# Silu through Tanh with a copied gate, and score pairs of the first batch one per step

**Trace summary.** One profiled execution on the slowest core, in us unless ns is written; L12 is line 12 of the kernel. 1 busy time (PEld: TensorE's weight loads), 2 busy tenths in 40 slices (PEclk: granted clock), 3 DMA queues, 4 the chain that ended last, 5 costly groups with the idle time before them and its releaser, 6 DMA issues. The chain is left out here.

```text
span 765.4 us, 13118 instructions
## 1 busy us (share of the span) xinstructions
PE 689.3 (90%) x4626; PEld 538.3 (70%) x4626; DVE 436.0 (57%) x951; ACT 280.3 (37%) x639; POOL 190.9 (25%) x226
## 2 busy tenths in 40 slices
PE   8789987888999999998999998889888999999992
PEld 6346664565676888887898797645555788888882
DVE  1233477668763545564555466345662377777777
ACT  4013553965615451371362252204344422222220
POOL 4011011212311431350241142230011124334421
PEclk9888998999999999999999999999998999999997
DMA  6995820001220001010020020553320001211201
GB/s 195 196 306 156 209 43 1 2 2 42 83 76 1 29 11 36 14 34 27 1 79 0 0 43 1 125 166 68 77 66 2 1 22 41 62 41 41 56 5 55
DMA packets 36750, 46.23 MB, mean 60 GB/s; under 512 B 4192, under 2 KB 28640, under 8 KB 36704
## 3 DMA queue, kind: packets, MB, share of 16 engines
q1 hardware_dynamic: 36192, 45.49, 22.1%
q10 hardware_dynamic: 512, 0.13, 0.1%
HBM read 31.78 MB, written 13.63 MB: 59 GB/s over the span
## 5 line engine op out<-in xcount | busy, mean ns | idle before, releaser
L1670 DVE TENSOR_REDUCE nmx<-pS 128x4 f32<-128x1024 f32 (+1 forms) x48 | 58.8, 1224 | 95.6 <-PE pS L537 95.6
L1380 ACT ACTIVATE pbuf<-pTO 128x1024 f32<-128x1024 f32 x48 | 49.1, 1023 | 106.6 <-PE pTO L557 106.6
L1217 POOL TENSOR_TENSOR pbuf<-pbuf,rinv 128x512 f32<-128x512 f32 x48 | 49.9, 1040 | 149.3 <-DVE rinv L1713 149.3
L1370 ACT ACTIVATE pbuf<-pS,nmax 128x128 f32<-128x128 f32 (+1 forms) x128 | 52.3, 417 | 91.7 <-DVE nmax L1707 91.5
L1223 POOL TENSOR_TENSOR rstd<-veps,mhalf 128x2 f32<-128x2 f32 x24 | 17.2, 718 | 193.7 <-DVE veps L1735 193.7
L1503 ACT ACTIVATE sg<-pS 128x512 f32<-128x512 f32 x34 | 20.3, 597 | 103.9 <-PE pTO L790 52.7
L988 PEld LDWEIGHTS pG<-wr,hid 128*128 128x128 f32 x408 | 53.3, 191 | 5.0 <-issue 2.5
L988 PE MATMUL pG<-wr,hid 128*128 128x256 f32 x408 | 54.4, 283 | 2.2 <-DVE X L2073 2.2
L2073 DVE SCALAR_TENSOR_TENSOR X<-pG,cwe,X 128x256 f32<-128x256 f32 x136 | 56.2, 476 | 0.0
L940 PE MATMUL pG<-stk,qr 128*128 128x512 f32 x192 | 51.5, 407 | 2.2 <-DVE X L1995 2.2
L790 PE MATMUL pS<-XTr,wr 128*128 128x512 f32 x204 | 53.4, 397 | 0.0
(11 more groups left out here) (206 smaller groups left out, 1446.5 us busy)
## 6 DMA issues: line engine op xcount, KB each, us to landing
stk<-qk_stacks SPq DMA_DIRECT2D x64, 192.0 KB, 4.4
wqkv<-in_wexp SPq DMA_DIRECT2D x17, 384.0 KB, 3.1
qk_stacks<-kr SPq DMA_DIRECT2D x8, 512.0 KB, 3.1
qk_stacks<-qr SPq DMA_DIRECT2D x8, 512.0 KB, 5.3
ww<-in_wwide SPq DMA_DIRECT2D x8, 512.0 KB, 3.7
qk_stacks<-kr SPq DMA_DIRECT2D x8, 256.0 KB, 2.2
qk_stacks<-qr SPq DMA_DIRECT2D x8, 256.0 KB, 3.8
X<-in_x SPq DMA_DIRECT2D x4, 256.0 KB, 2.9
```

The source lines that it names most:

```text
L1217: pool.tensor_tensor(v, v, rinv[:, u % N_P, 0:n].unsqueeze(2).broadcast_to(list(v.shape)), ALU.mult).then_inc(normed.sem, 1)
L1370: e = act.activation(dst[:, h, :], src[:, h, :], ACT.Exp, bias=nmax[:, u % N_P, h:h + 1], accum_out=rsum[:, u % N_P, h:h + 1])
L1380: act.activation(pexp[:, n % N_E, :, :], pTT[:, :, :], ACT.Exp).then_inc(n_exp.sem, 1)
L1670: dve.reduce_max(dst, pSS[:, :, :].rearrange("p e (h k) -> p e h k", h=4 if kind == "first" else 2), AX.X, negate=True).then_inc(n_max.sem, 1)
```

**Old kernel.**

| what | value |
|---|---|
| time, median of 3 runs | 768.24 us (762.0 to 773.78) |
| time of the profiled execution | 767.29 us |
| its span | 765.4 us |
| mean granted TensorE clock | 0.968 of full |
| TensorE matmuls busy | 689.3 us, 90% of the span |
| VectorE busy | 436.0 us, 57% |
| ScalarE busy | 280.3 us, 37% |
| GpSimd busy | 190.9 us, 25% |

**Task.**

```python
# block 2, for every batch of 256 rows
s  = 127.0 / max(abs(rms_norm(x)))
xq = clip(round(s * rms_norm(x)), -128, 127) / s
g  = silu(xq @ sign(W_g).T)          # 1024 columns
u  = xq @ sign(W_u).T
y  = (g * u) @ sign(W_d).T
# blocks 0 and 4
attn = softmax(where(causal, -inf, q @ k.T * scale)) ; out = (attn @ v) @ Wout.T
```

**Modification.** Silu(g) is computed as half of g times (1 + tanh(g/2)): ScalarE makes the Tanh and copies the gate out of its bank, VectorE adds one and multiplies by the gate, and a second VectorE instruction multiplies by the up result with a scale that holds the half and both quantisation scales. The scores of the first batch in each stream come one pair per step, those of the other batches two steps sooner than before, and the turned scores and all that hangs on them stand two steps sooner.

```diff
--- before.py
+++ after.py
@@ -51,7 +51,7 @@
 UW = 12
 N_P, N_PT = 4, 3
 N_E = 4
-T_LAG = 13
+T_LAG = 11
 SH = T_LAG + 2
 TAIL = SH - 2
 EARLY = (0, 3, 15, 27)
@@ -162,8 +162,10 @@
         frs = sb("frs", [P, 2])
         amax = sb("amax", [P, 2])
         fsc = sb("fsc", [P, 2])
-        finv = sb("finv", [P, 2])
+        fhalf = sb("fhalf", [P, 2])
+        fcube = sb("fcube", [P, 2])
         sg = sb("sg", [P, 2, 512])
+        gate = sb("gate", [P, 2, 512])
         pr = sb("pr", [P, 2, 512])
         prT = sb("prT", [P, 2, 512])
 
@@ -272,6 +274,7 @@
         signs = sem("signs")
         f_gate = sem("f_gate_done")
         f_silu = sem("f_gate_read")
+        f_half = sem("f_gate_times_one_plus_tanh")
         f_part = sem("f_down_part_done")
         f_added = sem("f_down_added")
         f_step = sem("f_step")
@@ -412,6 +415,13 @@
             if 0 <= s < B * UN and s % 2 == 0:
                 return s // UN, s % UN // 2
             return None
+
+        def score_pair(sub, s):
+
+            if 0 <= s < PAIRS:
+                return 0, s
+            at = pair(sub, s + 2)
+            return at if at is not None and at[0] > 0 else None
 
         def f_unit(o, at):
 
@@ -812,7 +822,7 @@
                     if o == 5:
                         project_values(sub, b)
                     for half in range(2):
-                        if o == 6 * half + 7:
+                        if o == 6 * half + 5:
                             turn_max(sub, b, half)
                         if o == T_LAG + 6 * half + 9:
                             turn_out(sub, b, half)
@@ -849,7 +859,7 @@
 
             def stream(sub, start):
                 for s in range(start, STEPS_END[sub]):
-                    at = pair(sub, s)
+                    at = score_pair(sub, s)
                     if at is not None:
                         if sub == 0 and s == 0:
                             pe.wait_ge(consts, 10)
@@ -1094,7 +1104,7 @@
                         store_keys(4, b, 1, k4_out)
                     for b, o in tasks(sub, s):
                         for half in range(2):
-                            if o == 6 * half - 5 and b >= 2:
+                            if o == 6 * half - 7 and b >= 2:
                                 load_stacks(sub, b, half)
 
             def load_group_qk(g):
@@ -1476,10 +1486,10 @@
                 if k is not None:
                     v = 4 * b + k
                     if v >= 2:
-                        result(act, "up", (v - 2) // 4, (v - 2) % 4)
+                        act.wait_ge(f_half, v - 1)
                     act.wait_ge(f_gate, v + 1)
-                    act.activation(sg[:, k % 2, :], pS[0], ACT.Silu,
-                                   scale=finv[:, k // 2:k // 2 + 1]).then_inc(f_silu, 1)
+                    act.activation(sg[:, k % 2, :], pS[0], ACT.Tanh, scale=fhalf[:, k // 2:k // 2 + 1])
+                    act.activation(gate[:, k % 2, :], pS[0], ACT.Copy).then_inc(f_silu, 1)
                 k = f_unit(o, 40)
                 if k is not None:
                     if 4 * b + k >= 2:
@@ -1520,7 +1530,7 @@
                     second_keys(KEYS_AT.index(s - 1))
                 for b, o in tasks(sub, s):
                     for half in range(2):
-                        if o == 6 * half + 9:
+                        if o == 6 * half + 7:
                             load_max(sub, b, half)
                         if o == T_LAG + 6 * half + 8:
                             copy_out(sub, b, half)
@@ -1850,7 +1860,8 @@
                     dve.reciprocal(fsc[:, :], amax[:, :]).then_inc(f_step, 1)
                     if b > 0:
                         result(dve, "up", b - 1, 3)
-                    dve.tensor_scalar(finv[:, :], amax[:, :], 1.0 / 127.0, None, ALU.mult).then_inc(f_step, 1)
+                    dve.scalar_tensor_tensor(fcube[:, :], amax[:, :], 0.5 / 127.0 ** 2, amax[:, :], ALU.mult, ALU.mult)
+                    dve.tensor_scalar(fhalf[:, :], amax[:, :], 0.5 / 127.0, None, ALU.mult).then_inc(f_step, 1)
                     dve.wait_ge(f_step, at + 7)
                     dve.tensor_scalar(fsc[:, :], fsc[:, :], 127.0, None, ALU.mult).then_inc(f_step, 1)
                 if o == 33:
@@ -1870,9 +1881,12 @@
                     dve.wait_ge(f_silu, v + 1)
                     if v >= 2:
                         full(dve, "prT", (v - 2) // 4, (v - 2) % 4)
+                    dve.scalar_tensor_tensor(pr[:, k % 2, :], sg[:, k % 2, :], 1.0, gate[:, k % 2, :],
+                                             ALU.add, ALU.mult).then_inc(f_half, 1)
+                    dve.wait_ge(f_half, v + 1)
                     bank, n = full(dve, "up", b, k)
-                    dve.scalar_tensor_tensor(pr[:, k % 2, :], bank[:, :], finv[:, k // 2:k // 2 + 1],
-                                             sg[:, k % 2, :], ALU.mult, ALU.mult).then_inc(gread[n], 1)
+                    dve.scalar_tensor_tensor(pr[:, k % 2, :], bank[:, :], fcube[:, k // 2:k // 2 + 1],
+                                             pr[:, k % 2, :], ALU.mult, ALU.mult).then_inc(gread[n], 1)
                 if o in (44, 48):
                     q = (o - 44) // 4
                     dve.wait_ge(f_part, 4 * b + 2 * q + 2)
@@ -1908,7 +1922,7 @@
                     if o == 6:
                         values(sub, b)
                     for half in range(2):
-                        if o == 6 * half + 8:
+                        if o == 6 * half + 6:
                             copy_max(sub, b, half)
                         if o == T_LAG + 6 * half + 10:
                             divide_out(sub, b, half)
```

**Predicted.** The prediction took TensorE, busy 90% of the span, to bound the kernel nearly everywhere. Minus 2 us in the feed-forward stretch and minus 2 us for each of two streams took 768.2 to 762 us, range 753 to 771 us.

**Outcome.** Slower: a run takes 2.8% more time than it did.

The changed kernel takes 786.88 us (median; 783.47 to 789.99) beside 771.01 us (762.0 to 774.54) for the kernel before in the same set of runs: ratio 1.0283, 95% interval 1.0176 to 1.0391. It is slower, as the whole interval lies above 1; whether by more than 2%, the interval leaves open.

The account below looks back on a forecast made before the run.

Parts of the forecast that it names:

- one of 2 us in the feed-forward stretch: Feed-forward, about 130 to 240 us: gain of 3 us from the loads and loss of 1 us from VectorE, minus 2 us.
- A loss of 1 us from VectorE: Feed-forward stretch: sixteen more VectorE products, some 12 us, overlap with other work and cost only 1 us.
- The price of the products: Feed-forward stretch: sixteen more VectorE products, some 12 us at the 0.75 us of the present one.
- A gain of 3 us from the loads: Feed-forward stretch: eleven ScalarE table loads, 14.1 us, go; sixteen copies, at most 11 us, come; gain of 3 us.
- Minus 2 us for each stream: Two attention streams: two steps and twenty fillers fewer, about 5 us of TensorE, mostly returning as waiting; 2 us gained each.
- their return as waiting: Streams: most of about 5 us returns as waiting in the 7.0 us between turning first maxima and first turned scores.
- The maxima are turned hardly sooner: Streams: six pairs still pass one after the other through a maximum on VectorE, so turning comes hardly sooner.
- The strongest way to the other side: Streams and feed-forward: waiting TensorE drops to the lower clock, VectorE's added 12 us stand fully in its path: about 785 us.

**Why the prediction was wrong.**

The prediction was 762 us, within 2% of before: a gain of 2 us in each of the two streams and one of 2 us in the feed-forward stretch. The kernel took 786.88 us, longer by 2.8% (ratio 1.0283).

The main cause of the outcome: each of the two parts of the change makes the kernel slower by itself. Silu through Tanh with the streams as before took 784.5 and 782.0 us in two runs, and 764.5 us with VectorE's added product left out, so that product is the whole loss of this part. The change of the streams with Silu as before took 778.9 us (ratio 1.0127). Taking the product out of the changed kernel leaves 779.3 us, taking the streams out leaves 782 to 784.5 us, neither step clear of the scatter between executions; each part alone costs 10 to 17 us, both together 16 to 22, so they do not add. In the trace of the changed kernel the streams lose 12 us ahead of the first feed-forward unit, and the product 7 us in the feed-forward stretch. A good half of the loss goes with TensorE's clock: the mean granted clock falls from 0.973 to 0.954, and at the 5.8 us per 0.01 of clock that a fit over 67 executions gives, with one level for each kernel, this is 11.1 of the 20.6 us between the mean spans; 9.4 us stay at an equal clock. What lowers the clock is seen at single places only, not for the whole.

Point by point:

- "A loss of 1 us from VectorE" for sixteen added products failed in size. The price of the products was right (12 us foreseen, 11 us measured), and so was that TensorE waits for this very engine; what was wrong is that the other work would cover them. With the streams as before the products are worth 17 to 20 us (784.5 and 782.0 us against 764.5 us). In the changed kernel TensorE stands still from 219 to 222.9 us:

```profile
216.12 0.60 PE L775 MATMUL pG<-ident,pr 128*128 128x128 f32 x4
...
217.94 1.13 PE L683 MATMUL pG<-cx,xkv 64*128 64x256 f32 x4
222.94 0.64 PE L766 MATMUL pG<-sgu,qT 128*128 128x512 bf16 x1 [3.88 <-DVE pr L1888]
223.37 1.06 PE L775 MATMUL pG<-ident,pr 128*128 128x128 f32 x4
```

What VectorE did meanwhile, one instruction after the other in the order of the program (start us, duration us):

```profile
217.60 1.87 DVE L1813 SCALAR_TENSOR_TENSOR z<-z,xmv,gam 128x256 f32<-128x256 f32 x2 [0.80 <-POOL xrs L1295]
219.50 0.88 DVE L1818 SCALAR_TENSOR_TENSOR z<-z,xrs,bet 128x256 f32<-128x256 f32 x2
220.42 0.69 DVE L1822 TENSOR_REDUCE xnm<-z 128x2 f32<-128x512 f32 x1
221.02 0.68 DVE L1884 SCALAR_TENSOR_TENSOR pr<-sg,gate 128x512 f32<-128x512 f32 x1
221.74 0.75 DVE L1888 SCALAR_TENSOR_TENSOR pr<-pG,fcube,pr 128x512 f32<-128x512 f32 x1
```

The product that frees the bank stands behind the layer norm and the softmax maximum of another batch, and the added product goes between them. With only the added product left out of the changed kernel the same wait was 2.11 us, and the four transposes behind it took 0.60 us instead of 1.06, at 2.4 instead of 1.2 GHz:

```profile
216.98 0.60 PE L766 MATMUL pG<-sgu,qT 128*128 128x512 bf16 x2 [2.11 <-DVE pr L1885]
217.42 0.60 PE L775 MATMUL pG<-ident,pr 128*128 128x128 f32 x4
```

All of TensorE's waits for the product rose from 4.9 to 9.4 us (4.7 us with the added product left out). A wait is not always followed by the lower level: in the first stream of the changed kernel two matmuls behind a wait of 1.84 us took 0.61 us, and the same two behind a wait of 2.70 us took 0.39 us.

- "A gain of 3 us from the loads" that ScalarE needs for changing between Silu and Exp was right in mechanism and close in size: no load is left in the stretch, and with Tanh, without the added product and with the streams as before, the kernel is 2.8 us faster than before, an amount not clear of zero. For Silu itself TensorE had waited 0.3 us only; its waits for ScalarE's copies of the turned products fell from 3.5 to 1.9 us.

- "Minus 2 us for each stream", each being two steps shorter, failed in sign. The steps and 20 fillers were counted as gain and their return as waiting was named, but not priced. (Each filler was priced at 0.27 us, a third of the 0.82 us of three that overlap; from start to start it is 0.22 us.) With the streams alone changed the kernel took 778.9 us, ratio 1.0127. In the first stretch of the changed kernel TensorE's waits for the DMA of maxima and for the copy of outputs rose from 3.5 to 7.0 us, and the granted clock fell from 0.85 to 0.78. The first part of that fall stands behind no new wait: from 24 to 42 us, where the six pairs now follow each other and the third batch's projections start 8.5 us later, the clock was 0.53 instead of 0.81. The wait just ahead is the same (4.8 us, 4.9 before), and from there to 40.9 us the trace shows one wait of TensorE, of 0.4 us. With the projections of the third and fourth batch also moved two steps sooner the clock there was 0.83. The stretch before the change, in the changed kernel, and with those projections moved (us; busy us of TensorE, its weight loads, VectorE, ScalarE, GpSimd; granted clock, DMA share, GB/s; one execution each):

```profile
24.00:42.00 18.00, 17.23 (x81) 10.14 (x82) 6.16 (x7) 1.80 (x5) 1.26 (x1) 0.81 0.92 194
```

```profile
24.00:42.00 18.00, 16.52 (x62) 6.99 (x62) 7.17 (x6) 0.00 (x0) 0.00 (x0) 0.53 0.92 204
```

```profile
24.00:42.00 18.00, 15.86 (x80) 8.59 (x81) 6.74 (x7) 2.81 (x8) 1.27 (x1) 0.83 0.92 202
```

With the turned scores sooner and the pairs where they were, the kernel took 838.9 us, and TensorE waited 38.5 us for that DMA in one execution; with the pairs sooner and the turned scores where they were, the first stream lost nothing in one trace. So the two steps taken from the lag cost, and the sooner pairs pay for most of them, but the projections that kept their steps now meet other work: the first copy of outputs stands behind the last batch's queries on ScalarE, and TensorE waits 2.3 us for it. Moving those projections along took 7 us from the loss ahead of the feed-forward unit in one trace, and nothing clear from the time (784.2 us).

- "The maxima are turned hardly sooner" was too mild: in the first stream they are turned at 46.4 us instead of 42.1, behind the stretch at the low clock and the later projections; with those projections moved along they are turned at 43.7 us.

- The strongest way to the other side was named: TensorE, idle before the first turned scores of both streams and waiting on VectorE, drops to the lower clock, and VectorE's 12 us stand fully in its path, "then about 785 us". The measured time lies near this number, and slower by over 2% was given a chance of 4%. But the number fits in part by luck. The clock did fall and TensorE did wait on VectorE; but before the first turned scores of block 4 both traces have 18 fillers and no idle stretch, and the added product makes up 7 of the 20.5 us of the trace, the streams the larger part. With half of the loss going with the clock, the range of 753 to 771 us was too narrow as well: the medians of the kernel before alone go from 762.4 to 772.2 us between sets of runs.

Open: why Silu through Tanh, with the streams as before, loses some 6 us ahead of the first feed-forward unit and 3 us in block 4, in both of its runs, where its instructions are those of before. It goes with the granted clock there (0.82 for 0.85 in the first stretch, with the same work) and with the product. TensorE's waits do not explain it: from 24 us up to the first feed-forward unit they sum to 17.6 us before, to 17.8 and 18.8 us in the two runs, and to 19.3 us with the added product left out, where the clock is the highest of these (0.88). How an instruction of a later stretch reaches it, no run shows.

**What to carry to other kernels.**

Where TensorE is 90% busy, price a change also by the clock that it may cost: set the spans of many executions against their mean granted clock, and compare variants at an equal clock. An instruction added to an engine that is 57% busy is not free if TensorE waits for a later entry of that engine's queue, as with the 16 products of 0.69 us here that cost 17 to 20 us: read who waits for the line, not how busy the engine is. A lag in a software pipeline is a budget for a DMA (here two steps less of it, with the scores in their old steps, took the kernel to 838.9 us), and moving one stage sooner moves it against everything that keeps its step.

**What the runs showed of the hardware.**

VectorE slowed while GpSimd ran. In the changed kernel two VectorE instructions with both inputs in SBUF, from 217.60 us, took 1.87 us together; the two after them, which are alike, took 0.88 us. GpSimd at that time:

```profile
217.53 1.26 POOL L1239 TENSOR_TENSOR stk<-XT,stk 128x512 fp32r<-128x512 f32 x1
```

In the kernel with Tanh and the streams as before a pair of the same kind took 2.78 us beside two such GpSimd instructions in a row (1.44 and 1.45 us). The Trainium skill, page "GPSIMD Engine Reference", section "Specifications", states that GpSimd shares its SBUF interfaces with VectorE and that VectorE instructions with two SBUF inputs contend; the trace agrees. The added product has two inputs in SBUF as well: its median is 0.69 us, its longest, in the changed kernel, 1.68 us from 187.91 us, beside a GpSimd instruction of 1.26 us from 187.78 us.

The granted clock differs between executions of one kernel, and with it the time: over 27 executions of the kernel before from 0.961 to 0.979, with spans from 759 to 771 us. A straight line through them leaves a scatter of 0.8 us out of 3.9, so at this size most of the scatter between executions goes with the clock.
